# A graph network of four layers on one core: a drain on GpSimd at every seventh gather of the gated messages

**Profiler page.** The page is one execution under the profiler, slowest core; times in us unless marked ns, Lnnn a source line. Parts: engine busy times, 40 slices in busy tenths (PEclk is TensorE's granted clock), DMA queues, the critical chain, the costliest instruction groups (busy, mean ns, idle before and its releaser), DMA issues.

```text
span 6666.4 us, 96623 instructions
## 1 busy us (share of the span) xinstructions
PE 5239.2 (79%) x32240; PEld 2939.2 (44%) x32240; DVE 4139.4 (62%) x8468; ACT 2419.6 (36%) x3464; POOL 2814.0 (42%) x2919
## 2 busy tenths in 40 slices
PE   2888888999799996666666666654888888888888
PEld 2555556777677773333333333334322222222223
DVE  7999995232423455555555555555677777777776
ACT  1444442000100013333333333331466666666665
POOL 1000000000000017777777777762466666666665
PEclk8999999999899997777777777776999999999998
DMA  2122224868486864444444444430111111111110
GB/s 55 78 87 96 87 92 165 268 209 267 132 268 208 267 191 130 131 137 130 136 131 131 136 131 133 133 113 13 39 46 41 46 41 46 42 45 46 41 47 18
DMA packets 295634, 758.61 MB, mean 114 GB/s; under 512 B 80552, under 2 KB 183128, under 8 KB 289144
## 3 DMA queue, kind: packets, MB, share of 16 engines
q1 hardware_dynamic: 217240, 595.36, 27.7%
q0 software_dynamic: 78176, 160.39, 9.0%
HBM read 589.37 MB, written 166.22 MB: 113 GB/s over the span
## 4 chain that ended last, share of the span: by engine, by line
PE 30%; POOL 28%; DVE 25%; issue 10%; ACT 5%; DVEq 1%; DMA 0%; SPq 0%; ACTq 0%; POOLq 0%
POOL GA L684 22%; PE p_e L913 18%; DVE VA L1804 10%; PE p_e L1033 6%; POOL VA L764 5%; ACT VA L1237 4%; DVE VA L1418 4%; DVE M L1418 4%; PE p_mm L1022 2%; PE p_mm L878 2%; DVE M L1412 1%; DVE VA L1412 1%; PE p_tr L865 1%; POOL VA L684 1%; PE p_tr L1047 1%
## 5 line engine op out<-in xcount | busy, mean ns | idle before, releaser
L684 POOL DMA_INDIRECT GA<-table_mg,VA x1568 | 1492.2, 952 | 2914.1 <-DMA table_mg<-VA 2411.6
L1804 DVE TENSOR_TENSOR VA<-VA,p_mm 128x1024 f32<-128x1024 f32 (+1 forms) x1274 | 1419.8, 1155 | 480.5 <-POOL VA L764 442.1
L764 POOL TENSOR_SCALAR VA<-VA 128x1024 f32<-128x1024 f32 (+1 forms) x1274 | 1243.7, 995 | 810.5 <-ACT VA L1237 810.5
L1237 ACT ACTIVATE VA<-p_e 128x1024 f32<-128x1024 f32 (+1 forms) x1274 | 1174.1, 972 | 749.6 <-PE p_e L1033 749.6
L951 PE MATMUL p_e<-GA,C 128*128 128x384 f32 x896 | 559.6, 800 | 695.4 <-DMA GA<-table_mg,VA 695.4
L951 PEld LDWEIGHTS p_e<-GA,C 128*128 128x128 f32 x896 | 271.7, 318 | 959.4 <-DMA GA<-table_mg,VA 763.7
L1047 PE MATMUL p_tr<-VA,GA 128*32 128x512 f32 (+1 forms) x5096 | 662.0, 593 | 0.5 <-DVE VA L1804 0.5
L1624 DVE TENSOR_TENSOR M<-GA,p_mm 128x1344 f32<-128x1344 f32 x112 | 174.0, 1554 | 746.7 <-ACT GA L1186 746.6
L913 PE MATMUL p_e<-GA 128*128 128x288 bf16 x4802 | 609.9, 288 | 10.8 <-DVEq L1576 10.8
L913 PE MATMUL p_e<-GA,VA 128*128 128x288 bf16 x4802 | 609.1, 287 | 10.5 <-DVEq L1576 10.5
L1033 PE MATMUL p_e<-T,GA 32*128 32x512 f32 x3528 | 615.2, 650 | 1.0 <-ACT VA L1237 0.8
(11 more groups left out here) (178 smaller groups left out, 6427.7 us busy)
## 6 DMA issues: line engine op xcount, KB each, us to landing
GA<-adj SPq DMA_DIRECT2D x98, 800.0 KB, 4.7
VA<-adj SPq DMA_DIRECT2D x98, 800.0 KB, 4.6
run_m<-R SPq DMA_DIRECT2D x112, 700.0 KB, 3.8
GA<-adj SPq DMA_DIRECT2D x98, 768.0 KB, 4.4
VA<-adj SPq DMA_DIRECT2D x98, 768.0 KB, 4.4
H<-adj SPq DMA_DIRECT2D x56, 896.0 KB, 5.1
adj<-GA SPq DMA_DIRECT2D x25, 1568.0 KB, 5.1
adj<-VA SPq DMA_DIRECT2D x24, 1568.0 KB, 5.1
```

The source lines that it names most:

```text
L684: pool.indirect_dma_start(out=to, out_offset=None, in_=of, in_offset=bass.IndirectOffsetOnAxis(ap=at, axis=0)).then_inc(s, 16)
L764: pool.tensor_scalar(e, e, HIGH, LOW, ALU.min, ALU.max).then_inc(clipped, 1)
L1237: act.activation(slot[k % SLOTS][:, :, 0:across(b)], p_four[:, 2 * e:2 * e + 2, 0:across(b)], ACT.Exp).then_inc(exps_ready, 1)
L1804: dve.tensor_tensor(e, e, p_mm[n % 2][:, 0:across(b)].unsqueeze(1).to_broadcast([P, 2, across(b)]), ALU.mult).then_inc(weighed, 1)
```

**Old kernel.**

| | us |
|---|---|
| median of 3 runs | 6675.46 (6672.47 to 6682.23) |
| the profiled execution | 6668.19 |
| its span in the trace | 6666.4 |
| GpSimd busy in the span | 2814.0 (42%) |
| PE, DVE, ACT busy | 5239.2 (79%), 4139.4 (62%), 2419.6 (36%) |
| share of the gathers' line (L684) in the chain that ended last | 22% |

**Computes.**

```python
edge_input = jnp.concatenate([x[src], edge_attr], axis=-1)
messages = _gelu(edge_input @ mW1 + mb1) @ mW2 + mb2
gates = jax.nn.sigmoid(_gelu(edge_input @ gW1 + gb1) @ gW2 + gb2)
aggregated = jax.ops.segment_sum(messages * gates, dst, num_segments=x.shape[0])
combined = jnp.concatenate([x, aggregated], axis=-1)
update = _gelu(combined @ uW1 + ub1) @ uW2 + ub2
h = x + update
```

**Change tried.** After the seventh and after the fourteenth gather of each batch, GpSimd drains: its next instruction isn't started until those before it have left the engine.

```diff
                     for j in range(U):
                         gather(G[0:CH, k % 2, j, 0:2 * D], table_mg, sources[:, U * k + j:U * k + j + 1],
                                rows_landed[k % 2])
+                        if j % BANKS == BANKS - 1:
+                            pool.drain()
```

**Estimate beforehand.** The prediction took GpSimd's stream of gathers as the bound and added 224 drains of 0.15 us, 34 us, to 6675 us, giving 6709 us, with a range of 6672 to 6785 us.

**Outcome.** Slower: a run takes 10.2% more time than it did.

| | before | after |
|---|---|---|
| median, us | 6672.76 (6665.81 to 6682.23, 8 runs) | 7355.84 (7346.74 to 7368.28, 8 runs) |
| span of the profiled execution, us | 6666.4 | 7349.3 |
| gated-message stage, first to last gather's start, us | 2468.3 to 4462.0 (1993.7) | 2465.5 to 5142.3 (2676.8) |
| GpSimd busy in the span, us | 2814.0 | 2813.6 |

The kernel became 683 us slower, a ratio of 1.1024 (95% interval 1.1012 to 1.1036). The stage of the gathers grew by 2676.8 - 1993.7 = 683.1 us, so the whole difference is there. Spread over the 224 drains it is 3.05 us each.

The account below looks back on a forecast made before the run.

Parts of the forecast that it names:

- The bound: Gated-message stage: GpSimd's stream of gathers sets the time, 1568 x 1.25 us making 1960 of the stage's 1994 us.
- the buffers don't gate: Between batches: a batch's last product ends at 2856.50 us, amid the next batch's gathers, about 9 us before its half is wanted.
- Nothing was to be given back: Gated-message stage: whatever a drain adds falls on the path in full, with no time recovered elsewhere.
- the price of one drain: Behind a gather on GpSimd: 0 to 0.30 us, taken as 0.15 us; 224 drains make 34 us.
- a hand-over that follows the gather's end: Steady 0.30 us between GpSimd's gathers: a drain should expose only part of another such gap, 0 to 67 us in sum.
- the only drain that GpSimd had: Between the copy at 4596.98 us and the memset at 4602.57 us: 5.30 us idle, perhaps waiting for a long memset's real end.
- the risk: All 224 added drains on GpSimd: at 1 us each they would take 224 us; no chance of its own given.

**Why the prediction was wrong.**

The prediction was 6709 us (6672 to 6785), slower by 34 us; the time was 7355.84 us. The direction was right; the rise was 20 times the one that was forecast.

**The bound was right.** It said that GpSimd's stream of gathers sets the stage's pace, so that what a drain adds falls on the end in full. GpSimd's idle time between gathers grew by 1205.9 - 524.5 = 681.4 us, the stage by 683.1 us and the kernel by 683 us.

**That the buffers don't gate was right** as well: the next batch's first gather started 1.031 to 1.033 us after the landing of the last batch's rows in every one of 111 cases, with no room for a wait for TensorE to free a buffer. Nothing was to be given back; 25 us were, as below.

**The step that failed is the price of one drain.** The prediction took the steady 0.30 us between two gathers for a hand-over that follows the gather's end, and so took the engine to be empty then; a drain was to expose half of one more such gap, 0.15 us. It cost 3.05 us. The end of a gather in the profile is the end of GpSimd's instruction and not of the transfer: the instruction takes 0.95 us, its rows land 2.6 us after its start, and a drain on GpSimd waited for them. Without a drain up to three gathers overlap in this way (a new one starts each 1.25 us), and the drain takes this overlap away.

**The main cause, shown.** The price is made of a wait for the landing and a restart:

- In the changed kernel 222 of 223 drains ended 0.322 to 0.324 us after the landing of the last gather's rows, and the next gather started 0.71 us after that, while the landing itself came between 2.56 and 4.53 us after the gather's start. One drain so costs (landing + 1.03) - 1.25 us: 2.63 + 1.03 - 1.25 = 2.41 us behind the seventh gather and 4.20 + 1.03 - 1.25 = 3.98 us behind the fourteenth. 112 x (2.41 + 3.98) = 716 us; with the gaps themselves in place of the medians it is 708 us. 683 us were measured, since the gap behind the first gather of each batch summed to 59 us in the kernel before, where it was 2.2 us in every eighth batch (13 times), and to 34 us in the changed one, which gives 25 us back. Why these 13 gaps went was not looked into.
- With SyncE's store held back until the rows had landed, and GpSimd's instructions untouched, the fourteenth gather's rows landed 1.6 us earlier, the gap behind it fell from 4.29 to 2.69 us, and the kernel took 7175.9 us. A fixed price could not have changed there.
- With a plain wait for the landing in place of each drain the kernel took 7074.2 us: 400 us for giving up the overlap. The other 282 us are the drain's own part: it ends 0.32 us after the landing and lets the next gather start 0.71 us later, where the wait lets it start after 0.26 us (224 x (1.03 - 0.26) = 173 us), and the rest, 282 - 173 = 109 us, is a fourteenth gather that lands later: 4.15 us after its start on average with the drains and 3.20 us with the waits, 106 us over 111 batches.
- With wait and drain one behind the other the kernel took 7357.8 us. Such a drain, which finds nothing under way, takes 0.61 us.

The Trainium skill, "Perfetto Trace Analysis", section "DMA Instruction — SWDGE (GPSIMD)", says that the profiler's end of such an instruction is when the last of the engine's processors has written its descriptors, and not when the data has moved. This case's trace agrees: 0.946 us to that end, 2.63 us to the landing.

**Why two prices.** The drain behind the fourteenth gather cost 1.6 us more than the one behind the seventh because SyncE stored the last batch's sums about 1.1 us ahead of that gather's start and loaded edge features 0.2 us ahead of it (medians), and the gather's rows landed behind them. This is a matter of phase: with the drains the store comes 2871.95 - 2853.12 = 18.8 us after a batch's rows have landed, and the last gather of the next batch starts about 1 us later. In the kernel before the same store came 14.0 us ahead of the fourteenth gather (median), among gathers for which nobody waits one by one. With the drains moved to the fourth and eleventh gather the kernel took 7178.5 us, with the store moved 7175.9 us, and either way both gaps were 2.7 us. With three quarters of the load left out it took 7293.9 us in one run, and the fourteenth gather's rows landed 3.55 us after its start in place of 4.20 us. With plain waits for the landing in place of the drains there were 30 batches in which the store went out 0.50 to 0.75 us after that gather's start; their rows landed 4.48 us after it, while the load moved nothing before 3.6 us, and in the one that has no load behind the store they landed at 4.08 us. So both transfers have a share.

**What the prediction had in hand.** It named the only drain that GpSimd had, with 5.30 us idle ahead of the memset behind it, and then set it aside. It also said that at 1 us each the drains would take 224 us, and called that the risk, but kept its range to 6785 us, which allows half a microsecond per drain. And the trace of the kernel before shows when a gather's rows are there, because TensorE waits for the fourteenth alone:

```profile
2864.72 0.95 POOL L684 DMA_INDIRECT GA<-table_mg,VA  x1 [0.30 <-issue]
...
2867.49 2.93 PE L951 MATMUL p_e<-GA,C 128*128 128x384 f32 x4 [6.47 <-DMA GA<-table_mg,VA]
```

The first row is the fourteenth gather of a batch; TensorE starts 2.77 us after it. The view of the gathers' line has a line on the landing too:

```profile
DMA to landing us min/median/max: 2.3/2.5/9.1
```

Its 2.5 us is not of these 1568 gathers, for which no landing is given there, but of the 70 others that the same line issues (`VA<-run_m,ends` and two more); it says the same. A drain that waits for the landing would have been 2.5 - 1.25 = 1.25 us at the least, 280 us in all. That branch belonged in the forecast with a chance of its own.

**What stays open.** What GpSimd's drain between a copy and a memset waits for wasn't tried: it left 5.30 us idle before the change and 4.14 us after it, though the last gather had started 43 us earlier. Nor is it known which part of the 0.71 us behind a drain is the drain's and which the gather's own start, nor how a store or a load on SyncE's queue holds up a gather's rows.

**What to carry to other kernels.**

Behind these gathers a drain on GpSimd was a wait for their data: price one from the issue-to-landing time and not from the instruction's duration, and add about one microsecond for its end and the restart (1.03 us here). If the order is needed, a wait on the landing semaphore is cheaper (400 us in place of 683 us here), and best is no wait on the stream that sets the pace. Once a stream waits for a landing, transfers of other queues that were harmless come onto its path, so look at what is issued within about a microsecond of the gather that is waited for.

**What the runs showed of the hardware.**

- A drain on GpSimd ended 0.323 us after the landing of the last indirect gather, in 222 of 223 cases within 0.322 to 0.324 us (1.19 us in the other), and the next gather started 0.709 us after it. A wait on the gathers' own semaphore let the next gather start 0.26 us after the landing.
- A drain with no gather under way took 0.609 us, and the next gather again started 0.71 us after its end.
- A gather of 128 rows of 768 bytes landed 2.6 us after its start in a quiet moment and 4.2 us after it (median) with a store of 700 KB issued on SyncE's queue 1.1 us ahead of it and a load of 256 KB 0.2 us ahead.
- It hung on the phase: with the store issued 0.50 to 0.75 us after the gather's start the rows landed 4.48 us after it (30 batches), with 0.75 to 1.00 us 2.75 us after it (54 batches), in the kernel with plain waits.
